# Scan sums in half-state units with part of the adds on GpSimd, and attention scores in three blocks of 64 rows with steps in pairs

**Profile.** The page is one execution under the profiler, slowest core; times in us unless marked ns, Lnnn a source line. Parts: engine busy times, 40 slices in busy tenths (PEclk is TensorE's granted clock), DMA queues, the critical chain, the costliest instruction groups (busy, mean ns, idle before and its releaser), DMA issues. The chain is left out here.

```text
span 7839.1 us, 66268 instructions
## 1 busy us (share of the span) xinstructions
PE 5760.8 (73%) x20508; PEld 1817.3 (23%) x20508; DVE 5275.5 (67%) x6448; ACT 4167.2 (53%) x4660; POOL 2468.8 (31%) x1952
## 2 busy tenths in 40 slices
PE   7000005477999779579999779669999778899998
PEld 3000002331222124222222124222222224222222
DVE  6788878966788778668878777668888788200001
ACT  4333311146888625248888524258888434366663
POOL 0677720005677400006667300017666200000000
PEclk8555557678999888779999888779999888899999
DMA  2899961228999921438999812449999613300002
GB/s 101 213 226 225 214 179 27 65 105 215 225 224 217 213 76 42 126 130 207 227 225 219 210 32 62 117 154 215 227 231 220 164 38 77 76 18 18 10 18 71
DMA packets 343057, 1108.77 MB, mean 141 GB/s; under 512 B 120108, under 2 KB 122616, under 8 KB 324312
## 3 DMA queue, kind: packets, MB, share of 16 engines
q1 hardware_dynamic: 248176, 650.03, 27.7%
q0 software_dynamic: 69632, 402.67, 26.6%
q10 hardware_dynamic: 24872, 51.61, 2.0%
HBM read 522.23 MB, written 179.31 MB: 89 GB/s over the span
## 5 line engine op out<-in xcount | busy, mean ns | idle before, releaser
L647 ACT ACTIVATE mix_p<-mix_ps_s,keep_temp 128x1024 f32<-128x1024 f32 x1760 | 2107.7, 1199 | 589.6 <-PE mix_ps_s L614 587.8
L869 DVE TENSOR_TENSOR_SCAN mix_ps_h<-mix_ps_h,mix_carry,mix_dbu 128x512 f32<-128x512 f32 x1536 | 1973.7, 1285 | 395.5 <-ACT mix_ps_h L786 191.2
L614 PE MATMUL mix_ps_s<-mix_q,mix_k 96*128 96x512 f16 x7040 | 1848.2, 386 | 252.2 <-DMA mix_v<-scratch_v 164.3
L825 POOL TENSOR_TENSOR mix_dbu<-mix_du,mix_bc 128x512 f32<-128x512 f32 x1536 | 2006.2, 1658 | 46.1 <-DMA mix_bc<-scratch_bc 33.2
L628 PE MATMUL mix_ps_o<-mix_p,mix_v 128*64 128x512 f32 x7040 | 1913.3, 622 | 11.1 <-ACT mix_o L671 10.9
L786 ACT ACTIVATE mix_ps_h<-mix_delta,keep_a 128x512 f32<-128x512 f32 x1536 | 1055.5, 687 | 797.4 <-DVE mix_hc L883 712.4
L883 DVE TENSOR_TENSOR mix_hc<-mix_ps_h,mix_bc 128x512 f32<-128x512 f32 x1536 | 1035.8, 674 | 255.4 <-DMA mix_y<-mix_hc 254.7
L614 PEld LDWEIGHTS mix_ps_s<-mix_q,mix_k 96*128 96x128 f16 x7040 | 549.2, 98 | 2124.0 <-issue 1252.3
L983 PE MATMUL l0post_ps_ps<-l0post_acc,keep_w_out 128*96 128x512 f32 x384 | 194.3, 645 | 1099.7 <-DVE l0post_acc L1032 1099.7
L1381 DVE SCALAR_TENSOR_TENSOR l1pre_qkv<-l1pre_pad,keep_dw,l1pre_qkv 96x2048 f32<-96x2048 f32 x384 | 880.6, 2339 | 3.7
L667 DVE COPY mix_o<-mix_ps_o 113x512 f32<-113x512 f32 x16 | 11.1, 691 | 1037.4 <-PE mix_ps_o L628 1037.4
(11 more groups left out here) (161 smaller groups left out, 4276.3 us busy)
## 6 DMA issues: line engine op xcount, KB each, us to landing
mix_y<-mix_hc POOLq DMA_DIRECT2D x256, 1536.0 KB, 11.9
mix_bc<-scratch_bc SPq DMA_DIRECT2D x512, 512.0 KB, 5.3
scratch_u<-l0pre_u_conv SPq DMA_DIRECT2D x12, 2048.0 KB, 6.3
scratch_z<-l0pre_z_silu ACTq DMA_DIRECT2D x12, 2048.0 KB, 6.7
mix_delta<-scratch_delta SPq DMA_DIRECT2D x48, 512.0 KB, 13.6
mix_du<-scratch_u SPq DMA_DIRECT2D x48, 512.0 KB, 15.9
scratch_y<-mix_y SPq DMA_DIRECT2D x16, 1536.0 KB, 18.1
l0post_y_in<-scratch_y SPq DMA_DIRECT2D x24, 1024.0 KB, 7.4
```

Source lines behind the costliest of these rows:

```text
L614: mm = pe.matmul(self.s_ps[:, g % self.s_bufs, cols], self.k[:, kv, t * 128:(t + 1) * 128], self.q[:, qb, part, cols], start=(part == 0), ...
L647: act.activation(self.p[:, g % 3, :], self.s_ps[:, g % self.s_bufs, :], ACT.Exp, bias=self.keep["temp"][:, 1, h:h + 1], scale=self.keep["t ...
L825: pool.tensor_tensor(dbu[:, q % DBUS, :], du[:, j % 2, m, cols], bc[:, a % BCS, 0, cols], ALU.mult).then_inc(dbu_ready, 1)
L869: dve.tensor_tensor_scan(h[:, q % HBANKS, :], h[:, q % HBANKS, :], dbu[:, q % DBUS, :], carry[:, col:col + 1], ALU.mult, ALU.add).then_inc ...
```

**Starting point.**

| what | before |
|---|---|
| median of 3 runs | 7,839.63 us (7,825.22 to 7,841.16) |
| the profiled execution: its own time / its span | 7,840.84 / 7,839.1 us |
| busy share of the span: PE, DVE, ACT, POOL | 73%, 67%, 53%, 31% |
| mean granted TensorE clock | 0.837 |
| scan alone | about 225 to 1,077 us |
| scan with attention, the first of three | about 1,790 to 2,705 us |
| last attention alone | about 6,755 to 7,770 us |
| adds of `hc` to `y`, issued by GpSimd | 256 of 1,536 KB, median 11.9 us from issue to landing |
| DMA engines busy, 600 to 800 us / 2,200 to 2,400 us / 7,000 to 7,200 us | 0.93 / 0.93 / 0.03 |
| PE busy, 2,200 to 2,400 us / 7,000 to 7,200 us | 188.00 / 200.00 us |

**Reference program.**

```python
# layer 0, d in 384 channels, n in 16 states, l in 4096 tokens
def step(hc, inp):
    d_t, B_t, C_t, u_t_ = inp
    dA = jnp.exp(d_t[..., None] * A)
    hc = dA * hc + (d_t * u_t_)[..., None] * B_t[:, None, :]
    y_t = jnp.einsum('bdn,bn->bd', hc, C_t)
    return (hc, y_t)
...
y = ys.transpose(1, 0, 2) + u_c * Dskip
# layer 1
q = _l2norm(q, axis=2)
k = _l2norm(k, axis=2)
attn = jnp.einsum('bhdn,bhdm->bhnm', q, k) * temperature[None]
attn = jax.nn.softmax(attn, axis=-1)
out = jnp.einsum('bhnm,bhdm->bhdn', attn, v)
```

**Patch.** In the scan, `hc` becomes five buffers of half a state (3 x 512 columns), `y` is laid out by halves, and each half has a chain of adds of its own with its own semaphore. Of every four states the first isn't added to `y` by a transfer: GpSimd adds it to the second in `hc`, and the sum goes out in one transfer. A finished half state is dealt with 8 pieces behind the inflow. The product `u * Dskip` that starts `y` moves from GpSimd to ScalarE.

In attention, q and k are stored and loaded in three blocks of 16 channels, each with the four products of parts on 64 rows. One half of the 1024 queries uses rows 0 to 63 and the other rows 64 to 127, so k is held twice on the partitions; a step has six score matmuls of 64 rows in place of four of 96. k has one buffer, reloaded by quarters as the scores have passed them. In `mix`, TensorE takes the scores of two steps, then the weighing of two. In `l1pre`, `vt` and `fin_x` lie in the buffer of k.

```diff
@@ -33,6 +33,10 @@
 QSCALE = 64.0
 VROW = 64
 SHIFT_FREE = 60.0
+SB = 16
+NSB = HD // SB
+PARTS = ((0, 0), (1, 0), (0, 1), (1, 1))
+QTR = KT // 4
 class Count:
...
+        self.dq = pick("q").rearrange("a h n r l -> (a h) r n l")
+        self.dk = pick("k").rearrange("a h n r l -> (a h) r n l")
...
-        self.k = ph.sb("k", [2 * HD, self.kv_bufs, L], F16)
+        self.k = ph.sb("k", [128, NSB, L], F16)
         self.v = ph.sb("v", [128, self.kv_bufs, KT, VROW])
-        self.q = ph.sb("q", [2 * HD, self.q_bufs, 2, TC], F16)
+        self.q = ph.sb("q", [128, self.q_bufs, NSB, BANK], F16)
...
+        self.k_in = [ph.sem(f"k_in{i}") for i in range(KT // QTR)]
...
+        return sum(16 * (3 if self.new_head(j) else 2) for j in range(i % 2, i + 1, 2))
+
+    def load_keys(self, sp, i, part):
+
+        if i >= 1:
+            sp.wait_ge(self.s_ready, KT * (i - 1) + QTR * (part + 1))
+        cols = slice(part * QTR * 128, (part + 1) * QTR * 128)
+        for half in range(2):
+            sp.dma_start(self.k[half * 64:(half + 1) * 64, :, cols], self.dk[self.units[i][0], :, :, cols]
+                         ).then_inc(self.k_in[part], 16)
     def load(self, sp, i):
         rows, col, kv, qb = self.unit(i)
-        sem = self.loaded[i % 2]
+        h, sem = self.units[i][0], self.loaded[i % 2]
         if i >= 2:
             sp.wait_ge(self.pv_done, KT * (i - 1))
         for half in range(2):
-            dst = slice(half * HD, (half + 1) * HD)
-            if self.new_head(i):
-                sp.dma_start(self.k[dst, kv, :], self.dk[half, rows, :]).then_inc(sem, 16)
-            for part in range(2):
-                sp.dma_start(self.q[dst, qb, part, :], self.dq[part, rows, ds(col, TC)]).then_inc(sem, 16)
+            sp.dma_start(self.q[half * 64:(half + 1) * 64, qb, :, :], self.dq[h, :, :, ds(col + half * BANK, BANK)]
+                         ).then_inc(sem, 16)
+        if i == 0:
+            for part in range(KT // QTR):
+                self.load_keys(sp, i, part)
         if self.new_head(i):
-            sp.dma_start(self.v[:, kv, :, 0:HD], self.dv[self.units[i][0]]).then_inc(sem, 16)
+            sp.dma_start(self.v[:, kv, :, 0:HD], self.dv[h]).then_inc(sem, 16)
     def store(self, sp, i):
...
-            cols = slice(half * BANK, (half + 1) * BANK)
-            for part in range(2):
-                mm = pe.matmul(self.s_ps[:, g % self.s_bufs, cols], self.k[:, kv, t * 128:(t + 1) * 128],
-                               self.q[:, qb, part, cols], start=(part == 0), stop=(part == 1))
+        if t % QTR == 0 and self.new_head(i):
+            pe.wait_ge(self.k_in[t // QTR], 32 * (self.order.index(self.units[i][0]) + 1))
+        for n in range(NSB):
+            for half in range(2):
+                rows, cols = slice(half * 64, (half + 1) * 64), slice(half * BANK, (half + 1) * BANK)
+                mm = pe.matmul(self.s_ps[:, g % self.s_bufs, cols], self.k[rows, n, t * 128:(t + 1) * 128],
+                               self.q[rows, qb, n, :], start=(n == 0), stop=(n == NSB - 1))
         mm.then_inc(self.s_ready, 1)
...
@@ -631,8 +649,17 @@
     def tensor(self, pe, g):
+        behind = 2
+        if self.pairs:
+            if g % 2 == 0:
+                return
+            self.scores(pe, g - 1)
+            if g >= 3:
+                behind = 3
         self.scores(pe, g)
         if g >= 2:
+            self.weigh(pe, g - behind)
+        if behind == 3:
             self.weigh(pe, g - 2)
         if g == self.steps - 1:
             self.weigh(pe, g - 1)
...
-        att = Attention(ph, keep, dram, b, units, *((2, 1) if scan else (3, 2)))
+        att = Attention(ph, keep, dram, b, units, *((2, 1) if scan else (3, 2)), pairs=True)
...
-        NG, NU = att.steps, len(units)
-        BCS, HBANKS, DBUS, HCS = 3, 3, 4, 2
+        NG, NU, LAG = att.steps, len(units), 8
+        BCS, HBANKS, DBUS, HCS = 3, 3, 4, 5
+        first = lambda a: a % 4 == 0
+        second = lambda a: a % 4 == 1
+        lands = lambda a: sum(not first(i) for i in range(a + 1))
+        sums = lambda a: sum(first(i) for i in range(a + 1))
...
-            y = ph.sb("y", [128, 2, DB, TC])
+            y = ph.sb("y", [128, 2, PIECES, DB, BANK])
             bc = ph.sb("bc", [128, BCS, 2, TC])
             dbu = ph.sb("dbu", [128, DBUS, BANK])
-            hc = ph.sb("hc", [128, HCS, DB, TC])
+            hc = ph.sb("hc", [128, HCS, DB, BANK])
             h = ph.ps("h", [128, HBANKS, BANK])
             carry = ph.sb("carry", [128, NST * DB])
...
+
+        keys_at = {STATES * (4 * (i - 1) + part + 1) // (4 * NU) + 2: (i, part)
+                   for i in range(1, NU) if att.new_head(i) for part in range(KT // QTR)}
...
         def store_y(sp, j):
-            sp.wait_ge(added, 16 * NST * (j + 1))
-            sp.dma_start(token("y", j), y[:, j % 2, :, :]).then_inc(y_stored[j % 2], 16)
+            for half in range(PIECES):
+                sp.wait_ge(added[half], 16 * lands(NST * (j + 1) - 1))
+                sp.dma_start(token("y", j)[:, :, half * BANK:(half + 1) * BANK], y[:, j % 2, half, :, :]
+                             ).then_inc(y_stored[j % 2], 16)
...
                         load_bc(sp, a)
+                        if a in keys_at:
+                            att.load_keys(sp, *keys_at[a])
...
+                        if i + 1 < NU and att.new_head(i + 1):
+                            for part in range(KT // QTR):
+                                att.load_keys(sp, i + 1, part)
...
+                def skip(j, m):
+
+                    act.wait_ge(chunk_in[j % 2][m], 32 * (j // 2 + 1))
+                    if j >= 2:
+                        act.wait_ge(y_stored[j % 2], 16 * PIECES * (j // 2))
+                    act.activation(y[:, j % 2, :, m, :], du[:, j % 2, m, :].rearrange("p (h l) -> p h l", h=PIECES), ACT.Copy,
+                                   scale=keep["inner"][:, 2, m:m + 1]).then_inc(y_init, 1)
+
                 def decay(q):
-                    j, n, m, _, cols = place(q)
-                    if n == 0:
-                        act.wait_ge(chunk_in[j % 2][m], 32 * (j // 2 + 1))
+                    j, n, m, a, cols = place(q)
+                    if q < DB:
+                        skip(0, q)
+                    if q % PER == 0 and NST - 7 <= n < NST - 7 + DB and j + 1 < NTC:
+                        skip(j + 1, n - (NST - 7))
                     if q >= HBANKS:
                         act.wait_ge(hc_ready, q - HBANKS + 1)
...
@@ -805,11 +857,6 @@
                 def start_block(j, m):
                     i = DB * j + m
-                    pool.wait_ge(chunk_in[j % 2][m], 32 * (j // 2 + 1))
-                    if j >= 2:
-                        pool.wait_ge(y_stored[j % 2], 16 * (j // 2))
-                    pool.tensor_scalar(y[:, j % 2, m, :], du[:, j % 2, m, :], keep["inner"][:, 2, m:m + 1], None,
-                                       ALU.mult).then_inc(y_init, 1)
                     pool.wait_ge(y_init, i + 1)
                     pool.tensor_tensor(du[:, j % 2, m, :], delta[:, j % 2, m, :], du[:, j % 2, m, :],
                                        ALU.mult).then_inc(du_done, 1)
...
-                def add_state(a):
-
-                    j = a // NST
-                    pool.wait_ge(hc_ready, PER * (a + 1))
-                    if a >= 1:
-                        pool.wait_ge(added, 16 * a)
-                    pool.dma_start(y[:, j % 2, :, :], hc[:, a % HCS, :, :], accum_op=ALU.add,
-                                   max_dma_last_dim=6144).then_inc(added, 16)
+                def finish_unit(u):
+
+                    a, half = divmod(u, PIECES)
+                    if first(a):
+                        return
+                    pool.wait_ge(hc_ready, DB * (u + 1))
+                    if second(a):
+                        pool.tensor_tensor(hc[:, u % HCS, :, :], hc[:, u % HCS, :, :], hc[:, (u - PIECES) % HCS, :, :],
+                                           ALU.add).then_inc(paired, 1)
+                        pool.wait_ge(paired, PIECES * (sums(a) - 1) + half + 1)
+                    if lands(a - 1) > 0:
+                        pool.wait_ge(added[half], 16 * lands(a - 1))
+                    pool.dma_start(y[:, a // NST % 2, half, :, :], hc[:, u % HCS, :, :], accum_op=ALU.add,
+                                   max_dma_last_dim=6144).then_inc(added[half], 16)
                 att.ones_beside_v(pool)
                 if not scan:
@@ -843,11 +896,12 @@
                         start_block(0, q)
                     inflow(q)
                     a, r = divmod(q, PER)
-                    if r == DBUS - 2 and a >= 1:
-                        add_state(a - 1)
+                    if q >= LAG and (q - LAG) % DB == 0:
+                        finish_unit((q - LAG) // DB)
                     if r == PER - 1 and a % NST >= NST - 1 - DB and a % NST < NST - 1 and a // NST + 1 < NTC:
                         start_block(a // NST + 1, a % NST - (NST - 1 - DB))
```

(68 more changed lines are left out.)

**Outcome.** The edit saved 3.7% of the run time.

The kernel after the change took 7,542.86 us in the median (7,538.59 to 7,549.32, 4 runs) beside 7,835.12 us before it (4 runs): ratio 0.9629, 95% interval 0.9612 to 0.9646, or 292 us less. The profiled execution took 7,549.32 us with a span of 7,547.4 us. The forecast was 7,430 us with a range of 7,290 to 7,640.

The account below looks back on a forecast made before the run. ScalarE was to bound the mixed stages, GpSimd the scan alone, TensorE the last attention. Gains of 255, 60 and 150 us, less 55, make 410 us: 7,430 us, range 7,290 to 7,640.

Parts of the forecast that it names:

- Last attention: Last 512 attention steps, where TensorE is never idle: about 0.3 us less per step, 150 us gained.
- Scan without attention: Scan running alone, 225 to 1,077 us: falls from 850 to about 790 us, limited by GpSimd, 60 us gained.
- Mixed stages: Three stages with scan and attention together: ScalarE becomes the limit, about 830 us each, 85 less, 255 in all.
- start and interplay: Mixed stages: allowance on top of ScalarE's about 785 us of work, bringing each stage to about 830 us.
- cuts the adds by a quarter: Scan's adding transfers: a quarter fewer, half the size, in two chains; GpSimd takes on 32 sums, 126 us.
- The deduction for doubled q and k storage and single-buffered keys: 55 us taken off the gain for these two and for unpaired steps in the projection stages.
- The counter-case, rows that don't overlap: Attention's score matmuls: row halves don't overlap, some 0.35 us more a step over 1,760 steps, about 8,150 us; slower 0.07.

**Why the prediction was right in sign and range, and too high in its gain.**

The change made the kernel 292 us faster (7,835.12 to 7,542.86 us), 410 were forecast. Stage by stage:

**Last attention: forecast 150 us, measured 166.** The forecast said that score matmuls on different rows of TensorE run side by side as those on different columns do, and that a step of 128 keys falls from 1.98 to about 1.65 us. The trace after shows twelve 64-row matmuls in 1.40 us and a step of 1.635 us. With the steps one by one again the stage was 935.0 us instead of 870.4, so 65 us come from the pairs and 102 from the three row blocks (1,036.8 to 935.0). The Trainium skill, TensorEngine Tiling (Array Packing), section Key Properties, says that a change of tiling mode drains TensorE; the 0.125 us that pairs save per step, with half as many changes, agree with it.

**Scan without attention: forecast 60 us, measured 44.** The forecast named GpSimd, with its new sums, as the new limit. With its sums cut to one column this stage fell from 815.9 to 763.4 us, so the sums do hold it up.

**Mixed stages, the three that have scan and attention together: forecast 3 x 85 = 255 us, measured 3 x 34 = 102. This is the step that failed.** It said that ScalarE becomes the limit at 785 us, with 45 us for start and interplay on top, 830 in all; measured were 893. With a quarter of the exponential's work taken away (91 us of ScalarE's time per stage) a mixed stage took 890.4 us against 892.9: ScalarE isn't the limit. Its 785 us were too high as well: they add the busy times of groups that overlap, and ScalarE was busy 733 us in such a stage before the change and 728 after it. With GpSimd's sums cut to one column, and nothing else, a mixed stage took 853.0. GpSimd's inflow, sum and issues share one stream; the forecast added up its work (740 us), found it below ScalarE's and dropped it. But the sums are not spread out. In the timeline of the scan without attention two of 3.6 us fall within 13 us, VectorE's scan uses an inflow every 1.84 us from four buffers, and it runs dry. In the mixed stage VectorE's idle time before its scans fell from 156.3 to 122.3 us without the sums, 34 of the 38 us that this stage gained. Start and end were undersized too: VectorE's first scan comes 45 us into a mixed stage, behind ScalarE's issues of the first loads of q, k and v, and its last scan ends 18 us before the next stage, 63 us where 45 were allowed for start and interplay together; 10 of the 63 come with the new loads, which the deduction below covers. What holds the stage at 853 us once the sums are gone was not settled.

**What held the mixed stages before.** The forecast named two things, TensorE's 822 us of steps and the chain of whole-state adds that come one after another, and lifted both. The runs bear this out. TensorE was busy for 837 of the 873 us from its first matmul to its last, and for 825 of the 871 us of scans an add was in flight. The new attention with the old scan made a mixed stage longer, 950.8 us in place of 926.9, because the adds still went one after another, at 13.1 us each. The new scan with the old attention made it 901.6, with TensorE busy for 834 of 856 us. Both together made it 892.9. In the whole kernel the new attention alone gained 67 us, the new scan alone 119, both together 292: 106 us come only when both limits go.

**The sums on GpSimd were taken as part of the gain, and are a loss.** The forecast lists "cuts the adds by a quarter" as relief. With every state added by transfer, in half states, the kernel took 7,457.62 us, 85 less than with one in four summed on GpSimd; by the profiled executions 43 us less in the scan without attention and 15 in each mixed stage. The halves, the two chains, five buffers and the skip product on ScalarE carry the scan's gain, together 87 us in the scan alone; which of these four does most was not tried. The Trainium skill, GPSIMD Engine Reference, section 3.1, measures about 2.6 cycles an element for such a sum, at 1.2 GHz; an estimate for 1,536 elements from that is 3.3 us. The trace has 3.4 to 4.0 us, a little above it.

**The deduction for doubled q and k storage and single-buffered keys: forecast 55 us, measured 21** in the stages outside `mix`. To these belongs the later start of the mixed stages: with the new scan and the old attention the first scan came 35 us into such a stage, with both parts new 45 us, which is 31 us for the three. Counted so, 52 us, the deduction was about right.

The counter-case, rows that don't overlap with 8,150 us, did not happen.

Main cause of the measured outcome: 166 us of the 292 are TensorE's shorter step in the last attention, where TensorE never idles (1,036.8 to 870.4 us). The rest comes from the scan stages, where the chain of whole-state adds is gone and TensorE's step is shorter at the same time, and it would be 85 us more without the sums that the same change put into GpSimd's stream.

**What to carry to other kernels.**

When every transfer waits for the one before it, the stage can't be shorter than their number times the time of one, also where the queues don't look full: 64 adds of 12.1 us each were in flight for 772 of the 824 us of scans in the scan alone, at a DMA share of 0.93. Two chains of half the size, with more buffers and one product moved to ScalarE, took that stage from 860.0 to 772.5 us with every byte still moved; a quarter of the adds fewer, with no work put in their place, would have given 9 us more (763.4). Two limits of nearly the same length hide each other: in the mixed stages lifting one alone gained 25 us or cost 24, and lifting both gained 34, so a part that brings nothing alone is worth a run together with the other. Before moving work onto an engine that feeds the critical one, compare the longest stretch in which it feeds nothing with what the buffers between them hold, not its busy total with the stage's length. Where several engines are within 15% of each other, test the named limit by shortening it; the one that the sum puts longest (ScalarE here) may have no say.

**What the runs showed of the hardware.**

Two matmuls of 64 rows on different halves of TensorE's rows ran side by side: 0.117 us each for 512 columns of f16 at a granted clock of 1.00, against about 0.24 us for one of 96 rows. In the first mixed stage TensorE idled 77.6 us ahead of its score matmuls before the change and 155.2 us after it, and the granted clock of the stage fell from 0.96 to 0.92, with more stretches at the lower of the clock's two levels (1.2 GHz). TensorE was busy 729 us there, for steps that would take 680 us at the last attention's pace of 1.635 us.

In the scan without attention, accumulating transfers from GpSimd reached, with the other loads, a DMA share of 1.01 and 244 GB/s, against 0.93 and about 222 GB/s with one whole-state add at a time, at which the share already looked near its end. GpSimd's issue of a transfer took 1.02 us for 768 KB and 1.20 us for 1,536 KB, so halving the transfers raised a mixed stage's issue time from 77 to 98 us with a quarter of the states no longer issued.
